# A graph attention layer with routed experts: the skip product is computed at the boundaries of the edge stage, and GpSimd gathers two groups ahead

### What does this kernel compute?

```python
x = x + gnn(layernorm(x))          # x: 6250 x 256 float32; 200000 edges, sorted by target
x = x + ffn(layernorm(x))          # 8 experts, each 256 -> 1024 -> 256, gelu; the top 2 of 8 per row

def gnn(xn):
    proj = (xn @ Wp.T).reshape(-1, 8, 32)
    s = leaky_relu(sum(proj * a_src)[src] + sum(proj * a_trg)[trg], 0.2)
    e = exp(s - max(s))
    out = segment_sum(proj[src] * (e / (segment_sum(e, trg)[trg] + 1e-16)), trg)
    out = out + (xn @ Wskip.T)     # the skip product
    return elu(out + bias)
```

### What does the change do?

The node stage keeps only the table product, now with the target scores in the same matmul (272 columns instead of 264), and stores the turned rows of a chunk in place of its skip rows. At each boundary SyncE loads a chunk of turned rows, and TensorE computes the skip product with the bias as a matmul of one row; VectorE adds it from PSUM. The normalized rows are stored ahead of the lists. In the expert stage the order of gather and scatter in the loop is exchanged, with a second gather ahead of it.

```diff
 # node stage
-            def skip_row(c, j):
...
-                nc.vector.tensor_tensor(srow[b][:, j, :], bank[4 + t % 2][0:NP, 0:ROW], bias_b[:], ALU.add
-                                        ).then_inc(srow_ready, 1)
...
             def project(t):
                 pe.wait_ge(xt_ready, t + 1)
-                for w, b, freed, done in ((w_table, 2, trow_ready, table_done), (w_skip, 4, srow_ready, projected)):
-                    if t >= 2:
-                        pe.wait_ge(freed, t - 1)
-                    for k in range(KD):
-                        mm = nc.tensor.matmul(bank[b + t % 2][0:NP, 0:ROW], xt[:, t % 2, k, :], w[:, k, :],
-                                              start=(k == 0), stop=(k == KD - 1))
-                    mm.then_inc(done, 1)
+                if t >= 2:
+                    pe.wait_ge(trow_ready, t - 1)
+                for k in range(KD):
+                    mm = nc.tensor.matmul(bank[2 + t % 2][0:NP, 0:ROW + H], xt[t // C % 2][:, t % C, k, :], w_table[:, k, :],
+                                          start=(k == 0), stop=(k == KD - 1))
+                mm.then_inc(table_done, 1)
...
-                sp.wait_ge(srow_ready, C * (c + 1))
-                for part in NODE_PARTS:
-                    sp.dma_start(chunk(skip_rows, c)[part], srow[c % 2][part, :, 0:D]).then_inc(srow_stored[c % 2], 16)
+                sp.wait_ge(xt_ready, C * (c + 1))
+                sp.dma_start(turned_rows[c], xt[c % 2][:].rearrange("p u k n -> p (u k n)")).then_inc(xt_stored[c % 2], 16)
 # edge stage, boundaries
+            def skips_of(c):
+                pe.wait_ge(xts_loaded, 16 * (c + 1))
+                for u in range(C):
+                    nc.tensor.matmul(skip_bank[u], m["ones"][0:1, 0:NP], m["bias_row"][:], start=True, stop=False)
+                    for k in range(KD):
+                        mm = nc.tensor.matmul(skip_bank[u], xts[:, u, k, :], m["w_skip"][:, k, :],
+                                              start=False, stop=(k == KD - 1))
+                mm.then_inc(skip_psum, 1)
...
+                    pe.wait_ge(peak_dve, 6)
                     pe.wait_ge(consts, 2)
-                else:
+                skips_of(c)
+                if c:
                     ranks_of(c - 1)
                     list_of(c - 1)
...
-                dve.wait_ge(skin_loaded, 16 * len(NODE_PARTS) * (c + 1))
-                nc.vector.tensor_tensor(skin[:], x1, skin[:], ALU.add).then_inc(skin_used, 1)
+                dve.wait_ge(skip_psum, c + 1)
+                four = [t[:, 0:4, :].rearrange("p (b h) d -> p b h d", b=2) for t in (x1, skin[:])]
+                step(nc.vector.tensor_tensor(four[1], four[0], four_skips, ALU.add))
+                nc.vector.tensor_tensor(skin[:, 4, :], x1[:, 4, :], skip_bank[4], ALU.add).then_inc(skin_used, 1)
+                settle()
...
             def load_chunk(c):
                 if c:
-                    sp.wait_ge(ex_ready, c)
+                    sp.wait_ge(skip_psum, c)
+                sp.dma_start(xts[:].rearrange("p u k n -> p (u k n)"), turned_rows[c]).then_inc(xts_loaded, 16)
+                if c:
                     sp.wait_ge(x_used, c)
-                for part in NODE_PARTS:
-                    sp.dma_start(skin[part], chunk(skip_rows, c)[part]).then_inc(skin_loaded, 16)
-                if c:
                     sp.wait_ge(x_added, c)
                 for part in NODE_PARTS:
                     sp.dma_start(xin[part], chunk(x, c)[part]).then_inc(xin_loaded, 16)
 # expert stage
 @@ load_order, after the last expert
                 load_order(end, 0)
+                load_order(sp.snap(end + 1), 0)
 @@ GpSimd
                 with pool.Fori(first, end) as g:
-                    gather(pool.snap(g + 1))
                     scatter(g)
+                    gather(pool.snap(g + 2))
                 return end
 
             gather(0)
+            gather(1)
             load(1)
             with pool.Fori(0, NX - 2) as e:
                 load(e + 2)
                 groups(e)
```

More of the change, by code:

```diff
@@ L97, in gnn_ffn @@
     table = nc.dram_tensor("proj_table", (N, ROW), F32).ap()
-    skip_rows = nc.dram_tensor("skip_rows", (N, D), F32).ap()
+    turned_rows = nc.dram_tensor("turned_rows", (CHUNKS, P, C * KD * NP), F32).ap()
     normed = nc.dram_tensor("normed_rows", (N, D), F32).ap()
@@ L112, in gnn_ffn @@
             iota=sb("iota", [P, P]), iota_p=sb("iota_p", [P, 1]), ident=sb("ident", [P, P]),
-            lower=sb("lower", [P, P]), ones=sb("ones", [P, P]), zero16=sb("zero16", [P, ROW], BF16),
+            ones=sb("ones", [P, P]), zero16=sb("zero16", [P, ROW], BF16),
             begun=ctx.enter_context(nc.semaphore("begun")),
-            cap_row=sb("cap_row", [P, NX]), ident_r=sb("ident_r", [P, P], F32R),
+            cap_row=sb("cap_row", [P, NX]),
             acc=sb("acc", [NP, NT + 2, ROW]), neg_bound=sb("neg_bound", [P, 1]),
@@ L119, in gnn_ffn @@
             result_row=sb("result_row", [NP, NT, 2]), counts=sb("counts", [1, NX, 4], I32),
-            br=sb("br", [NP, NX]), wr=sb("wr", [P, KD, NX]), rows_all=sb("rows_all", [P, ROWBUF, SET, ROW]),
+            w_skip=sb("w_skip", [P, KD, D]), bias_row=sb("bias_row", [1, D]), br=sb("br", [NP, NX]), wr=sb("wr", [P, KD, NX]), rows_all=sb("rows_all", [P, ROWBUF, SET, ROW]),
         )
@@ L134, in gnn_ffn @@
             edge_tables(nc, m, bank, src, dst)
-            node_phase(nc, m, bank, x, Wp, a_src, a_trg, Wskip, bias, Wr, br, table, skip_rows)
+            node_phase(nc, m, bank, x, Wp, a_src, a_trg, Wskip, bias, Wr, br, table, turned_rows)
             spare = m["rows_all"][:].rearrange("p b s d -> p (b s d)")
@@ L141, in gnn_ffn @@
                      expert_inputs=(W1, W2, ln_g, ln_b, b1, b2))
-            edge_route_phase(nc, m, bank, table, x, skip_rows, normed, order)
+            edge_route_phase(nc, m, bank, table, x, turned_rows, normed, order)
         expert_phase(nc, m, bank, normed, order, y2, ln_g, ln_b, W1, b1, W2, b2)
@@ L240, in _ @@
             nc.vector.tensor_scalar(ident[:], iota[:], m["iota_p"][:], None, ALU.is_equal).then_inc(consts, 1)
-            nc.vector.tensor_scalar(m["lower"][:], iota[:], m["iota_p"][:], None, ALU.is_gt).then_inc(consts, 1)
-            nc.vector.tensor_scalar(m["ident_r"][:], iota[:], m["iota_p"][:], None, ALU.is_equal)
             nc.vector.tensor_scalar(m["cap_row"][:], iota[:, 0:NX], float(CAP), None, ALU.mult).then_inc(consts, 1)
@@ L328, in _ @@
         def _(pe):
-            pe.wait_ge(consts, 5)
+            pe.wait_ge(consts, 4)
             for c in range(EC):
@@ L358, in _, with node_phase @@
             nc.scalar.copy(m["src_tab"][:, STEPS * G:STEPS * G + ROUND * SET], m["src_tab"][:, 0:ROUND * SET])
-def node_phase(nc, m, bank, x, Wp, a_src, a_trg, Wskip, bias, Wr, br, table, skip_rows):
+def node_phase(nc, m, bank, x, Wp, a_src, a_trg, Wskip, bias, Wr, br, table, turned_rows):
     with ExitStack() as ctx:
@@ L375, in node_phase @@
         a_heads = sb("a_heads", [P, KD, 2 * H])
-        bias_b = sb("bias_b", [NP, ROW])
-        w_table, w_skip = sb("w_table", [P, KD, ROW]), sb("w_skip", [P, KD, ROW])
+        w_table, w_skip = sb("w_table", [P, KD, ROW + H]), m["w_skip"]
         xin, xn = ([sb(f"{name}{b}", [NP, C, D]) for b in range(2)] for name in ("xin", "xn"))
-        xt = sb("xt", [P, 2, KD, NP])
+        xt = [sb(f"xt{b}", [P, C, KD, NP]) for b in range(2)]
         stats, mv = sb("stats", [NP, C, 6]), sb("mv", [NP, 2, C, 2])
         std, rstd = sb("std", [NP, 2, C]), sb("rstd", [NP, 2, C])
-        trow, srow = ([sb(f"{name}{b}", [NP, C, ROW]) for b in range(2)] for name in ("trow", "srow"))
+        trow = [sb(f"trow{b}", [NP, C, ROW + H]) for b in range(2)]
         st_all, st_rest, ss_all = (sb(name, [NP, NT, H]) for name in ("st_all", "st_rest", "ss_all"))
@@ L390, in node_phase @@
         w_turned, w_ready, max_step, max_pe = sem("w_turned"), sem("w_ready"), sem("max_step"), sem("max_pe")
-        x_loaded, trow_stored, srow_stored = sems("x_loaded"), sems("trow_stored"), sems("srow_stored")
+        x_loaded, trow_stored, xt_stored = sems("x_loaded"), sems("trow_stored"), sems("xt_stored")
         stat_step, aggregated, std_done, rstd_done, xn_ready = (sem(s) for s in (
             "stat_step", "n_aggregated", "std_done", "rstd_done", "xn_ready"))
[L394 to L397, removed]
+        xt_psum, xt_ready, table_done, trow_ready, scores_kept = (sem(s) for s in (
+            "xt_psum", "xt_ready", "table_done", "trow_ready", "scores_kept"))
+        m["spent_by_nodes"] = [*x_loaded, *trow_stored, *xt_stored, stat_step, aggregated, std_done, rstd_done, xn_ready,
+                               xt_psum, xt_ready, table_done, trow_ready, scores_kept,
                                w_loaded, heads_zero, heads, w_turned, w_ready, max_step, max_pe, st_step]
@@ L419, in _ @@
                     sp.dma_start(a_cols[:, k, :], a.rearrange("o (c q) f -> (q f) (o c)", c=KD)).then_inc(w_loaded, 16)
```

(98 more changed lines are left out.)

### Where does the old version spend its time?

The page is one execution under the profiler, slowest core; times in us unless marked ns, Lnnn a source line. Parts: engine busy times, 40 slices in busy tenths (PEclk is TensorE's granted clock), DMA queues, the critical chain, the costliest instruction groups (busy, mean ns, idle before and its releaser), DMA issues. The chain is left out here.

```text
span 3080.8 us, 45868 instructions
## 1 busy us (share of the span) xinstructions
PE 2054.7 (67%) x12634; PEld 1764.9 (57%) x12635; DVE 1909.5 (62%) x5050; ACT 877.6 (28%) x2255; POOL 1771.6 (58%) x1833
## 2 busy tenths in 40 slices
PE   3865666666666657566666665766548898899980
PEld 2744444544454445454455554555448898899980
DVE  7556666666675567675668576776645555555645
ACT  1321122121132223222223232322224444444530
POOL 1036777777777777777777777777323233333320
PEclk7977788788888878878788877776769999999995
DMA  1543444444444444444545454445332122212118
GB/s 55 165 123 96 109 108 108 109 107 109 108 123 108 109 121 109 114 125 108 131 109 131 109 131 123 122 126 131 76 111 65 49 59 64 64 50 60 43 38 249
DMA packets 193874, 320.06 MB, mean 104 GB/s; under 512 B 79093, under 2 KB 125754, under 8 KB 193808
## 3 DMA queue, kind: packets, MB, share of 16 engines
q0 software_dynamic: 90256, 255.49, 30.3%
q1 hardware_dynamic: 93972, 55.20, 7.2%
q10 hardware_dynamic: 9580, 8.64, 0.9%
HBM read 278.09 MB, written 40.27 MB: 103 GB/s over the span
## 5 line engine op out<-in xcount | busy, mean ns | idle before, releaser
L794 POOL DMA_INDIRECT rows_all<-proj_table,idx x1568 | 1510.3, 963 | 670.1 <-issue 665.2
L843 PE MATMUL banks<-weighed,onehot 128*128 128x264 f32 x3136 | 1028.0, 484 | 604.0 <-DVE weighed L969 603.8
L843 PEld LDWEIGHTS banks<-weighed,onehot 128*128 128x128 f32 x3136 | 704.1, 236 | 763.0 <-issue 630.1
L1284 ACT ACTIVATE banks<-score,neg_bound 128x32 f32<-128x32 f32 x392 | 114.1, 291 | 1321.9 <-DVE score L962 1321.8
L969 DVE TENSOR_TENSOR weighed<-rows_all,banks 128x1024 f32<-128x1024 f32 x392 | 474.2, 1210 | 0.9 <-ACT banks L1284 0.9
L959 DVE TENSOR_TENSOR raw_score<-rows_all,target 128x32 f32<-128x32 f32 x392 | 74.8, 191 | 577.8 <-DMA rows_all<-proj_table,idx 553.8
L1547 ACT ACTIVATE hid<-banks,params 128x256 f32<-128x256 f32 x416 | 197.6, 477 | 346.7 <-PE banks L1502 346.7
L935 DVE TENSOR_TENSOR onehot<-banks,key_tab 128x512 f32<-128x512 f32 x397 | 270.5, 682 | 0.0
L1596 DVE TENSOR_TENSOR hidl<-hid,hidh 128x256 fp32r<-128x256 f32 x416 | 169.8, 424 | 155.6 <-ACT hidh L1541 155.1
L1502 PE MATMUL banks<-f_xth,w1h 128*128 128x256 f32 x832 | 239.1, 287 | 17.4 <-ACT hid L1547 11.8
L1651 POOL DMA_INDIRECT xrow<-normed_rows,comes_from x106 | 109.3, 1031 | 240.3 <-PE banks L1490 130.1
(11 more groups left out here) (285 smaller groups left out, 2928.0 us busy)
## 6 DMA issues: line engine op xcount, KB each, us to landing
rows_all<-proj_table,idx POOLq DMA_INDIRECT x1568
rows_all<-in_L_ffn_W_dram POOLq DMA_DIRECT2D x14, 1024.0 KB, 6.7
c_y<-results_by_token SPq DMA_DIRECT2D x10, 1120.0 KB
proj_table<-trow SPq DMA_DIRECT2D x10, 577.5 KB
xin<-in_x_dram SPq DMA_DIRECT2D x10, 560.0 KB
skip_rows<-srow SPq DMA_DIRECT2D x10, 560.0 KB
r_skin<-skip_rows SPq DMA_DIRECT2D x10, 560.0 KB
r_xin<-in_x_dram SPq DMA_DIRECT2D x10, 560.0 KB
```

The source lines that it names most:

```text
L794: nc.gpsimd.indirect_dma_start(rows[u][:, i, :], None, table, bass.IndirectOffsetOnAxis(ap=idx[pair][:, col:col + 1], axis=0)).then_inc(ga ...
L843: mm = nc.tensor.matmul(acc_bank[u // 2 % 2][:, 0:ROW], onehot[u][:, i, :], weighed[:, k * SET + i, :], start=(u % 2 == 0 and i == 0), sto ...
L1284: nc.scalar.activation(factor[u % 2], score[k][:], ACT.Exp, bias=m["neg_bound"][:]).then_inc(factor_ready[k], 1)
```

### How long did it take before?

| what | value |
| --- | --- |
| time, median of 3 (lowest to highest) | 3078.05 us (3075.85 to 3078.27) |
| profiled execution: time, span | 3082.42 us, 3080.8 us |
| TensorE busy | 2054.7 us, 67% of the span |
| VectorE busy | 1909.5 us, 62% |
| ScalarE busy | 877.6 us, 28% |
| GpSimd busy | 1771.6 us, 58% |
| mean granted TensorE clock | 0.823 of full speed |
| skip rows added to the tiles, node stage | 72.2 to 183.3 us |
| skip sum at the ten boundaries | 861.2 to 2209.1 us |
| first and last row gather of the expert stage | 2263.9 and 2976.4 us |

### Faster or slower?

New time over old: 0.9927, so faster.

The changed kernel takes 3053.86 us (median of three, 3049.0 to 3059.6) against 3078.05 us: 24.2 us less, ratio 0.9927 with a 95% interval of 0.9908 to 0.9946. The forecast was 3027 us, 3003 to 3053.

The account below looks back on a forecast made before the run. The prediction took GpSimd to bound the edge stage and TensorE to pace the node stage; 3078 - 28 (node stage) + 5 (last boundary) - 28 (expert stage) = 3027 us, range 3003 to 3053.

Parts of the forecast that it names:

- The node stage: Node stage: without the skip product about 53 us of TensorE work goes, half given back as waits; minus 28 us.
- the forecast's half: Node stage: half of the about 53 us saved returns, as ScalarE's two copies and VectorE's statistics show as waits.
- The expert stage: Expert stage: of 14.8 us lost at each of six weight loads, about 5 us comes back; 28 us in all.
- The sixth start: Expert stage: the 14.8 us loss at a weights' load was counted six times, about 5 us of each coming back.
- The boundaries: Edge-stage boundaries: 15 matmuls take about 9 us; VectorE's extra 10 us costs nothing at nine, the last adds 5 us.
- The row it started from: Last round before the change: four matmuls of 264 columns took 3.70 us, 0.92 us each.
- not 40: Edge stage: eight row buffers let GpSimd run some 40 us ahead while VectorE does a boundary.
- the forecast's way to a slower kernel: Edge stage: boundaries outgrow the eight buffers, GpSimd stalls about 10 us at each of nine; about 3115 us; slower 0.06.
- the forecast's 5 us: Last boundary: VectorE's longer stand is exposed there, plus 5 us.

### Why the change was worth half of what was forecast

The change made the kernel 24.2 us faster (3078.05 to 3053.86 us) where 51 us was forecast, and the time lies just above the range of 3003 to 3053 us. In the profiled execution, 22.8 us shorter than before, the node stage without the skip product gave 27.6 us and the new order of gather and scatter 12.5 us, and the skip product at the boundaries took back 9.8 us in the edge stage and 7.8 us behind it. The direction was right, and so were the waits that were named; two of the sum's terms were mis-sized. 15.5 us of the shortfall lies in the expert stage and 12.6 us in the edge stage and the last boundary; the median execution has no trace, and the profiled one is 5.7 us slower.

**The node stage came out at its size, but not by its parts.** TensorE was said to set the pace, with half of the 53 us of skip matmuls returning as waits. Measured: 27.6 us less, against 28. But of idle time only 7.4 us returned (11.5 to 18.9 us), nearly all of it TensorE's wait for ScalarE's copies (11.2 to 18.7 us). The 53 us counted matmul records that overlap: from start to start the skip matmuls held TensorE for 45 us. And the granted clock fell from 0.98 to 0.87, so that the table product took 55.3 us from start to start instead of 46.4 us. That these came to the forecast's half is luck.

**The expert stage was mis-sized, the main miss.** The forecast had it that the weights' load keeps the scatter back, that VectorE waits for the scatter to land, and that about 5 us would come back at each of six expert starts. The mechanism is what the trace shows: where an expert's first group waited 10.5 us for gathered rows, TensorE now waits 7.6 us for normalized rows, because VectorE stands 8.0 us for that scatter. The size was off, and the 5 us had no working behind them. Five changes of expert gave 3.0 to 4.0 us each, 16.5 us in all: TensorE's wait there fell only by some 3 us at each (10.2 to 11.7 us before, 7.4 to 7.6 us now), 15.7 us in all, and the lower clock behind it stayed (0.68 to 0.79 in the 8 us behind the five waits before, 0.66 to 0.81 after). The sixth start was miscounted: before the change the gap of 26.7 to 27.9 us between scatters stands at five places, and the first expert, where it doesn't stand, lost 4.0 us, since the second gather now stands ahead of the second expert's load. So 12.5 us came back instead of 28. Both parts are shown: with the first scatter put ahead of the load the expert stage fell by another 55.3 us and the kernel to 2990.4 us; with that load ahead of the gather the first stretch fell from 57.5 to 51.0 us. The Trainium skill says, on the page PSUM — Partial Sum Buffer (Engine vs sequencer instructions), that GpSimd's queue is strictly first in, first out. The 55.3 us from an exchange in that queue alone agrees with it. The Trainium skill also says, on the page Perfetto Trace Analysis (DMA Instruction — SWDGE (GPSIMD)), that the profile's end of such an instruction is the end of writing descriptors and not of moving the data. The trace agrees: the scatter's row ends at 2373.74 us, and VectorE is released at 2376.67 us, 2.9 us later.

**The boundaries were right in kind, but priced at one clock.** The forecast took 9 us for the 15 matmuls, a clock between the two levels, a wait of 10 us for VectorE that GpSimd's eight buffers hide, and 5 us at the last boundary. The row it started from, 0.92 us for a matmul, was measured at a granted clock of 0.55 and gives 13.9 us for 15. The product takes 7.9 us where TensorE is granted 2.4 GHz and 15.8 us at 1.2 GHz. At seven of the ten boundaries the forecast fits: a wait of 8.5 to 10.2 us and no stall of GpSimd over 1.3 us (the first had 11.6 us, without a stall). At the ninth, at 1.2 GHz, VectorE waits 17.0 us, and the buffers don't reach: GpSimd stalled 7.5 us. VectorE's pause from one weighing to the next was 27 us at eight of nine boundaries before, 33 to 38 us at the first eight after, and 43.7 us at the ninth; less the 7.5 us, the buffers reach some 36 us by this estimate, not 40. GpSimd's waits for buffers rose from 4.9 to 17.1 us in all, and the edge stage took 9.8 us more. In an execution of the kernel with the second expert's load first, whose edge stage is the same, three boundaries had waits of 17.7 us, and GpSimd waited 31.1 us in all. The stall was the forecast's way to a slower kernel, at one boundary instead of nine in the profiled execution.

The last boundary was at the lower clock as well: VectorE waited 12.45 us there, and the stretch to the first expert gather grew by 7.8 us. In two other executions, with the skip product moved alone and with the second expert's load first, it was at 2.4 GHz, with waits of 5.33 and 5.15 us, which is the forecast's 5 us; but the stretch took 71.1 and 69.5 us there against 70.6 us before, so the wait was made up behind the skip sum.

With five matmuls instead of 15 VectorE waited at most 4.0 us and GpSimd never over 0.3 us, so the wait comes from the matmuls and not from what came with them. What the edge stage loses by it goes by the clock: with all 15 and no wait over 13.7 us it took 1991.6 us in one execution, against 1991.4 us with five.

What the skip move is worth by itself: with the expert stage's order left as before, the kernel took 3063.7 us, 11.7 us less than before (3054.2 to 3064.7 us by execution). The other half is the order of gather and scatter.

What was not isolated: from the last skip sum to the first expert gather the changed kernel takes 51.4 us instead of 54.8 us. Storing the normalized rows ahead of the lists would explain it, but no run took it alone. Nor does a run show why a boundary falls to the lower clock in one execution and not in another.

### What carries over to other kernels?

When a wait is taken away, look at what the same queue still holds behind the same obstacle: here the gather was moved past the load and the scatter wasn't, and the kernel gave up 55 us of 68 by it. A wait hidden in a queue of buffers is free only up to their depth, so compare the wait at the lower TensorE clock (17.0 us here), not at a mean one (10 us), with what is left of it. Cut the traces into stages before the sum is judged: a total that is off by half can hold one term of the right size, made of other parts than were forecast, and another wrong by a factor of two.

### What was unexpected of the hardware?

The same boundary of nearly the same program ran at a granted clock of 1.00 in one execution and 0.50 in another, 7.9 against 15.8 us for the product. In the round before the slow one TensorE was idle 2.89 us ahead of the last sums, which then ran at 0.65 (2092.0 to 2095.4 us); before the fast one it was idle 2.27 us at that place. In the four traced executions with all 15 matmuls GpSimd's waits for buffers and the length of the edge stage go together: 9.1 us and 1991.6 us, 17.1 and 2003.8, 31.1 and 2013.0, 30.9 and 2015.2. So executions of one kernel can differ: the changed kernel took 3049.0 to 3059.6 us, the one before 3075.85 to 3078.27 us, though not all of these executions have a trace. The page TensorE: Matmul & The Clock Gate of the Trainium skill (What's actually happening) says that the same kernel can run different numbers of matmuls at the low clock from run to run. The two executions here, of programs with the same edge stage, agree with it.
